# Node pass from feature-major rows, more places for finished rows, and a moved share of scatters in a two-layer graph network

**Trace summary.** One profiled execution on the slowest core, in us unless ns is written; L12 is line 12 of the kernel. 1 busy time (PEld: TensorE's weight loads), 2 busy tenths in 40 slices (PEclk: granted clock), 3 DMA queues, 4 the chain that ended last, 5 costly groups with the idle time before them and its releaser, 6 DMA issues. The chain is left out here.

```text
span 3478.1 us, 49454 instructions
## 1 busy us (share of the span) xinstructions
PE 2805.5 (81%) x13076; PEld 1449.9 (42%) x13076; DVE 2770.3 (80%) x4488; ACT 1693.0 (49%) x3638; POOL 2154.2 (62%) x1964
## 2 busy tenths in 40 slices
PE   5776888888888887996899996567666388888887
PEld 0002344545445555442344442344443244445454
DVE  8994788898888876564466665999998499999997
ACT  5664555555555541442455553333333366666665
POOL 6777777777777774777000001888887775555555
PEclk9998988898898975998899998887887789898988
DMA  7784233232333322642333333666666344444442
GB/s 223 247 250 125 82 88 88 87 91 87 88 88 90 86 61 64 193 129 87 102 109 110 110 110 98 194 202 199 199 202 191 99 143 137 137 136 136 141 131 81
DMA packets 351673, 453.83 MB, mean 130 GB/s; under 512 B 84215, under 2 KB 185318, under 8 KB 351466
## 3 DMA queue, kind: packets, MB, share of 16 engines
q10 hardware_dynamic: 166014, 258.72, 23.0%
q1 hardware_dynamic: 122732, 133.74, 12.0%
q0 software_dynamic: 62720, 58.88, 7.4%
HBM read 287.97 MB, written 168.59 MB: 131 GB/s over the span
## 5 line engine op out<-in xcount | busy, mean ns | idle before, releaser
L462 POOL DMA_INDIRECT Gr<-in_x,gidx x784 | 837.5, 1068 | 257.7 <-issue 231.0
L1426 POOL DMA_INDIRECT Gr<-y_rows,gidx x392 | 494.7, 1262 | 614.0 <-DMA gidx<-in_src_groups 494.8
L1437 POOL DMA_INDIRECT out_rows<-Oe,sidx x392 | 427.3, 1090 | 273.4 <-ACT Oe L1501 178.4
L1119 ACT ACTIVATE R<-ps,b1c 128x512 f32<-128x512 f32 x294 | 202.1, 690 | 348.8 <-PE ps L1230 333.3
L1230 PE MATMUL ps<-XT,w 64*128 64x512 f32 x1176 | 293.8, 618 | 0.0
L1219 PE MATMUL ps<-R,w 128*64 128x512 f32 x1176 | 286.4, 608 | 1.2 <-ACT R L1119 0.7
L1168 DVE TENSOR_SCALAR R<-ps,b1c 128x512 f32<-128x512 f32 x294 | 220.6, 751 | 82.2 <-PE ps L1230 77.0
L1082 POOL DMA_INDIRECT z_rows<-late,late_idx x208 | 202.3, 972 | 106.7 <-issue 65.8
L778 DVE TENSOR_TENSOR_SCAN GM<-ps,GM,X_nodes 128x512 f32<-128x512 f32 x194 | 246.7, 1276 | 9.3 <-DVE X_nodes L828 7.0
L578 PE MATMUL ps<-HT,wlr 128*128 128x512 f32 x392 | 234.4, 729 | 21.6 <-ACT HH L665 19.6
L563 PEld LDWEIGHTS ps<-wfq,GM 128*128 128x128 f32 x1568 | 235.4, 238 | 15.0 <-issue 14.7
(11 more groups left out here) (226 smaller groups left out, 6744.8 us busy)
## 6 DMA issues: line engine op xcount, KB each, us to landing
X_nodes<-in_x ACTq DMA_DIRECT2D x196, 256.0 KB, 3.2
X_edges<-x_ends ACTq DMA_DIRECT2D x196, 256.0 KB, 2.8
z_rows<-hn ACTq DMA_DIRECT2D x98, 256.0 KB, 2.1
x_ends<-Gr SPq DMA_DIRECT2D x98, 256.0 KB, 2.3
Zt<-z_rows SPq DMA_DIRECT2D x98, 256.0 KB
y_rows<-Y SPq DMA_DIRECT2D x98, 256.0 KB
Y_nodes<-y_rows ACTq DMA_DIRECT2D x98, 256.0 KB, 3.1
out_rows<-On ACTq DMA_DIRECT2D x98, 256.0 KB
```

Of the source, the lines that this page charges most:

```text
L462: eng.indirect_dma_start(out=Gr[:, t.slot(), 2 * g + side, :], out_offset=None, in_=a["x"], in_offset=bass.IndirectOffsetOnAxis(ap=gidx[:, ...
L1119: eng.activation(R[:, t.slot(1, 2), 0, k], pH[2 * k][:, :], ACT.Relu, bias=b1c[:, k:k + 1]).then_inc(relu_a, 1)
L1426: eng.indirect_dma_start(out=Gr[:, i % RING, g, :], out_offset=None, in_=y_rows, in_offset=bass.IndirectOffsetOnAxis(ap=gidx[:, EU - 1 - i ...
L1437: eng.indirect_dma_start(out=out, out_offset=bass.IndirectOffsetOnAxis(ap=sidx[:, i, g:g + 1], axis=0), in_=Oe[:, i % RING, g, :], in_offs ...
```

**Old kernel.**

| | before |
|---|---|
| time, median of 3 (us) | 3469.36 (3466.82 to 3469.38) |
| the profiled execution's own time (us) | 3479.84 |
| its span (us) | 3478.1 |
| TensorE busy, share of the span | 2805.5 us, 81% |
| VectorE busy | 2770.3 us, 80% |
| ScalarE busy | 1693.0 us, 49% |
| GpSimd busy | 2154.2 us, 62% |

**Computes.**

```python
h = relu(ln(x))
g = gatv2(h, src, dst)                 # attention over edges, four heads, summed into receivers
z = h + g
z1 = bn(z, gamma1, beta1)
y = z1 + relu(z1 @ W1 + b1) @ W2 + b2
x = x + bn(y, gamma2, beta2)
h = relu(ln(x))
hh, Q, K, V = split(h @ W + b)
eta = sigmoid(Q[dst] + K[src] + edge_attr @ We + be)
out = x + hh + segment_sum(eta * V[src], dst)
```

**Change tried.**

`EARLY_UNITS` goes from 46 to 53. Stage three stores, beside `y_rows`, its feature-major tile as `y_cols` (not turned). In the last stage's node pass ScalarE loads `y_cols` one step ahead and applies the batch norm in place with a scale and a bias per partition (`col2`); TensorE turns the result into PSUM; VectorE adds `x` from there in one operation, where it had a product and two additions. The edge pass's finished rows `Oe` get 24 places, where they had 4.

```diff
--- before.py
+++ after.py
@@ -35,7 +35,7 @@
 GROUPS = 4
 UNIT = P * GROUPS
 RING = 4
-EARLY_UNITS = 46
+EARLY_UNITS = 53
 FAR = float(1 << 22)
 EPS = 1e-5
 NEG_SLOPE = 0.2
@@ -124,6 +124,7 @@
     z_rows = dram("z_rows", (NP, D))
     x_ends = dram("x_ends", (EU, P, 2 * GROUPS * D))
     y_rows = dram("y_rows", (NP, D))
+    y_cols = dram("y_cols", (NT, P, 512))
     yd_rows = dram("yd_rows", (EU, P, GROUPS * D))
     ys_rows = dram("ys_rows", (EU, P, GROUPS * D))
     o_rows = dram("o_rows", (EU, P, GROUPS * D))
...
@@ -1060,6 +1062,7 @@
                                           Y[:, t.slot(4)].rearrange("p (u f) -> p u f", u=2)
                                           ).then_inc(y_stored[t.slot(4)], 16)
                         else:
+                            eng.dma_start(y_cols[i - ET], YT[:, t.slot(4)]).then_inc(cols_stored[t.slot(4)], 16)
                             eng.dma_start(tiles(y_rows)[i - ET], Y[:, t.slot(4)]
                                           ).then_inc(y_stored[t.slot(4)], 16)
 
@@ -1070,6 +1073,7 @@
                 eng.wait_ge(back_stored, 32)
                 for s in range(RING):
                     eng.wait_ge(y_stored[s], 16 * len(range(s, TT, RING)))
+                    eng.wait_ge(cols_stored[(ET + s) % RING], 16 * len(range(s, NT, RING)))
 
             @block.gpsimd
             def _(eng):
@@ -1150,6 +1154,7 @@
                         await_unit(eng, xt_ready, t, 2)
                         if n >= RING:
                             eng.wait_ge(yy_ready, n - RING + 1)
+                            eng.wait_ge(cols_stored[s], 16 * (n // RING))
                         await_free(eng, rows_out, t, 2)
                         o, x1, ff = YT[:, s], XT[:, s], pY[t.slot(2, 2)][:, :]
                         if n < 0:
@@ -1299,10 +1304,14 @@
             SP = sb(c, "SP", [D, 2, UNIT])
             GT = sb(c, "GT", [D, 2, UNIT])
             AG = sb(c, "AG", [P, RING, UNIT])
-            Oe = sb(c, "Oe", [P, RING, GROUPS, D])
+            HELD_OUT = 24
+            Oe = sb(c, "Oe", [P, HELD_OUT, GROUPS, D])
             fold2 = sb(c, "fold2", [1, 2, D])
+            fold2t = sb(c, "fold2t", [1, 2, 2, D])
+            col2 = sb(c, "col2", [P, 2])
             pT, pE, pV, pO = ps[0:2], ps[2:4], ps[4:6], ps[6:8]
             pS, pD = ps[0], ps[1]
+            pY = ps[2:4]
 
             chain = sem(c, "chain4")
             var_ready = sem(c, "var_ready4")
...
@@ -1436,10 +1444,10 @@
                     for g in range(GROUPS):
                         eng.indirect_dma_start(
                             out=out, out_offset=bass.IndirectOffsetOnAxis(ap=sidx[:, i, g:g + 1], axis=0),
-                            in_=Oe[:, i % RING, g, :], in_offset=None, bounds_check=last_row,
-                            oob_is_err=False).then_inc(scattered[i % RING], 16)
-                for s in range(RING):
-                    eng.wait_ge(scattered[s], 16 * GROUPS * len(range(s, EU, RING)))
+                            in_=Oe[:, i % HELD_OUT, g, :], in_offset=None, bounds_check=last_row,
+                            oob_is_err=False).then_inc(scattered[i % HELD_OUT], 16)
+                for s in range(HELD_OUT):
+                    eng.wait_ge(scattered[s], 16 * GROUPS * len(range(s, EU, HELD_OUT)))
 
             @block.scalar
             def _(eng):
@@ -1463,12 +1471,21 @@
                 eng.wait_ge(fold_rstd_ready, 1)
                 eng.activation(st[:, 8], st[:, 7], ACT.Exp, scale=-0.5).then_inc(fold_rstd_ready, 1)
 
+                def load(t, lag):
+                    await_free(eng, n_.xf_ready, t, lag)
+                    for dst, src in ((n_.Y, y_cols), (n_.X, tiles(a["x"]))):
+                        eng.dma_start(dst[:, t.slot(lag)].rearrange("p j d -> p (j d)"),
+                                      src[t.unit(lag)]).then_inc(n_.loaded[t.slot(lag)], 16)
+
                 def nodes(t):
+                    if t.first(0):
+                        load(t, 0)
+                    if t.has(-1, NT):
+                        load(t, -1)
                     if t.has(0, NT):
-                        await_free(eng, n_.v2_ready, t, 0)
-                        for dst, src in ((n_.X, a["x"]), (n_.Y, y_rows)):
-                            eng.dma_start(dst[:, t.slot()].rearrange("p j d -> p (j d)"),
-                                          tiles(src)[t.unit()]).then_inc(n_.loaded[t.slot()], 16)
+                        y = n_.Y[:, t.slot()].rearrange("p j d -> p (j d)")
+                        await_slot(eng, n_.loaded, t, 0, 32)
+                        eng.activation(y, y, ACT.Identity, bias=col2[:, 1:2], scale=col2[:, 0:1]).then_inc(y_scaled, 1)
                     if t.has(4, NT):
                         await_unit(eng, turned, t, 4)
                         await_free(eng, proj_ready, t, 4)
@@ -1497,8 +1514,10 @@
                         mm.then_inc(x2_ready, 1)
                     if t.has(7, EU):
                         await_unit(eng, out_ready, t, 7)
-                        await_slot_free(eng, scattered, t, 7, 16 * GROUPS)
-                        eng.activation(Oe[:, t.slot(7)].rearrange("p g d -> p (g d)"),
+                        u = t.unit(7)
+                        if u >= HELD_OUT:
+                            eng.wait_ge(scattered[u % HELD_OUT], 16 * GROUPS * (u // HELD_OUT))
+                        eng.activation(Oe[:, u % HELD_OUT].rearrange("p g d -> p (g d)"),
                                        pO[t.slot(7, 2)][:, 0:GROUPS * D], ACT.Copy).then_inc(oe_ready, 1)
                     if t.has(0, EU):
                         i, s = t.unit(), t.slot()
...
@@ -1561,8 +1581,11 @@
                 eng.memset(live[:], 1.0).then_inc(live_ready, 1)
                 eng.wait_ge(fold_rstd_ready, 2)
                 fold_shift(link, eng, st, st[:, 8], vec2[:, 0], vec2[:, 1], off2[:, :], fold2[:, 0], fold2[:, 1])
+                for q in range(2):
+                    link(eng.tensor_copy(fold2t[:, :, q], fold2[:, :, :]))
                 eng.sem_inc(folded, 1)
                 eng.wait_ge(spread, 1)
+                eng.tensor_copy(col2[:, :], pO[1][:, 0:2]).then_inc(col2_ready, 1)
                 link(eng.tensor_copy(sc2b[:, :], pO[0][:, 0:D]))
                 link(eng.tensor_copy(sh2b[:, :], pO[0][:, D:2 * D]))
                 eng.wait_ge(w_zeroed, ZEROED - 1)
@@ -1579,20 +1602,18 @@
                 eng.tensor_copy(live[:, :, 1], last[:, :, :]).then_inc(live_ready, 1)
 
                 def nodes(t):
-                    if t.has(2, NT):
-                        await_slot(eng, n_.loaded, t, 2, 32)
-                        if not t.first(2):
-                            await_unit(eng, n_.v2_ready, t, 3)
-                        eng.tensor_tensor(n_.v1[:, :, :], n_.Y[:, t.slot(2)],
-                                          sc2b[:, :].unsqueeze(1).to_broadcast([P, ROWS, D]),
-                                          ALU.mult).then_inc(n_.v1_ready, 1)
                     if t.has(6, NT):
                         await_unit(eng, proj_ready, t, 6)
                         await_slot_free(eng, rows_stored, t, 6)
                         eng.tensor_tensor(On[:, t.slot(6)], n_.xf[:, t.slot(6)].rearrange("p j d -> p (j d)"),
                                           pO[t.slot(6, 2)][:, :], ALU.add).then_inc(on_ready, 1)
                     if t.has(2, NT):
-                        plus_x(eng, t, n_)
+                        await_slot(eng, n_.loaded, t, 2, 32)
+                        await_unit(eng, y_turned, t, 2)
+                        await_free(eng, on_ready, t, 2)
+                        eng.tensor_tensor(n_.xf[:, t.slot(2)].rearrange("p j d -> p (j d)"),
+                                          n_.X[:, t.slot(2)].rearrange("p j d -> p (j d)"),
+                                          pY[t.slot(2, 2)][:, :], ALU.add).then_inc(n_.xf_ready, 1)
                     if t.has(4, NT):
                         await_unit(eng, n_.rstd_ready, t, 4)
                         await_unit(eng, n_.xc_ready, t, 4)
@@ -1602,11 +1623,9 @@
                             in1=n_.rstd[:, t.slot(4)].unsqueeze(2).to_broadcast([P, ROWS, D]),
                             op0=ALU.max, op1=ALU.mult).then_inc(n_.h_ready, 1)
                     if t.has(2, NT):
-                        plus_shift(eng, t, n_)
+                        row_sums(eng, t, n_)
                     if t.has(3, NT):
                         sum_squares(eng, t, n_)
-                    if t.has(2, NT):
-                        row_sums(eng, t, n_)
                     if t.has(2, NT):
                         center(eng, t, n_)
 
@@ -1676,11 +1695,23 @@
 
                 eng.wait_ge(folded, 1)
                 eng.matmul(pO[0][:, 0:2 * D], ones[0:1, :], fold2[:, :, :].rearrange("o k d -> o (k d)"),
-                           start=True, stop=True).then_inc(spread, 1)
+                           start=True, stop=True)
+                for k in range(2):
```

(24 more changed lines are left out.)

**After the run.** Change in run time: -4.8%.

The changed kernel takes 3302.76 us (median of 4, 3299.37 to 3304.61) against 3469.37 us (4 runs): ratio 0.9516, 95% interval 0.9499 to 0.9532, so 167 us less.

The account below looks back on a forecast made before the run. VectorE was taken as the node pass's limit, with TensorE and ScalarE near it holding the step at 4.2 us; 69 + 40 + 22 = 131 us saved gave 3338 us, range 3293 to 3385.

Parts of the forecast that it names:

- the three mechanisms: Last stage's node pass 69 us saved, edge pass stall 40 us, scatters moved from stage three to stage one 22 us.
- a sum of 131: Whole kernel: 69 us from node pass, 40 from edge pass and 22 from stages one and three, 131 us saved.
- both halves: Last stage: shorter node pass saves 69 us; 24 places let edges run through the remaining gathering, saving about 40 us.
- the size of the node step: Last stage's node pass: 4.2 us a tile in place of 4.88, though VectorE alone would need 3.7.
- That margin: Node pass: step taken as 4.2 us, since three engines waiting for each other within a step will not reach 3.7.
- The saving in the node pass: Last stage's node pass: 98 x 0.7 = 69 us saved.
- ScalarE: Node pass: gets a 128x512 pass of about 0.63 us; with its three DMA issues comes near 3.7 us a tile.
- The stall of the edge pass: Around 2775 us, edges starve with 4 places before the first scatter; about 40 us, all gone with 24 places.
- Stages one and three: Moving 7 units takes 36 us out of stage three, adds about 12 to stage one; 22 us left after a remainder.
- The rival, TensorE at its lower clock through the node pass (3595 us),: Node pass: TensorE gets only its lower clock, 6.8 us a tile, 188 us more, less 62: 3595 us; slower 0.03.

**Why the prediction was right, and where it was off.**

The forecast was 3338 us with a range of 3293 to 3385; measured were 3302.76 us. The direction and the three mechanisms held and the time lay in the range, but the sizes did not: the gain was 167 us against a sum of 131.

- *Main cause: a shorter node pass that can reach the end.* VectorE, which was full before and is full after, has six operations a node tile where it had eight, and the node pass went from 493 to 381 us. With one VectorE operation per tile put back the time rose by 62 us to 3364.51 us. The gain lands only because finished edge rows have 24 places: with 4 places and all else of the change the kernel took 3409.07 us, 106 us more, since GpSimd's program has no scatter before its last gather and VectorE then stood still for 109 us. The places alone, on the old node pass, gave 46 us, and everything but the places 58; both together gave 165 (all three against the 3467.34 us of the kernel before that was measured beside these runs). The prediction had both halves and knew that the edges must run through the remaining gathers.
- *The step that failed: the size of the node step.* The prediction computed 6 x 0.61 = 3.7 us a tile for VectorE and then took 4.2 us, because three nearly full engines that wait for each other would not reach 3.7. That margin was the miss: the step measured 3.78 us, and VectorE idled 0.1 us of it. The prediction took TensorE's old time, 3.3 us a tile at a clock of 0.85, added 0.7 for the new turns and got 4.0 us, "unless its clock rises with the load". It rose: from 2200 to 2500 us TensorE was busy 42 to 43 of every 50 us and the granted clock stood at its upper level (1.00, 2.4 GHz), where it was 0.82 in the mean from 2200 to 2600 us before. TensorE needed about 43.28 x 3.78 / 50 = 3.3 us a tile. The Trainium skill ("TensorE: Matmul & The Clock Gate", Part 1: The HAM clock gate) describes a clock that follows the activity of TensorE between two levels; the two node passes agree with it. Busy time alone does not tell the clock in these runs, though: with one VectorE operation put back TensorE was busy 36.2 of 50 us at 1.00, where before the change it was busy 36.3 of 50 us at 0.76 in one stretch, with a third fewer matmuls. The saving in the node pass, put at 69 us, measured 112 (109 with the longer preparation of the stage).
- *ScalarE.* It was put near 3.7 us a tile with its three DMA issues; it was busy 2.4 us and took 0.78 more to issue the two loads. Its new pass, the scaling, was put at 0.63 us and took 0.81, and the loads of `y` took 3.7 us to land, longer than the old 3.1. Neither counted: the loads are issued one step ahead, and the 1.2 us a tile that ScalarE is not busy ahead of the scaling, with those issues in them, lie inside VectorE's step.
- *The stall of the edge pass*, when its 4 places were full. Put at 40 us from a half-empty window, it was one wait of VectorE of 46.0 us; the edge pass shrank by 51. The list of waits would have given the size directly.
- *Stages one and three*, the seven units of scatters moved between them. Expected 22 us; the last stage starts 17 us earlier in the trace, and with 46 early units put back the time was 21 us longer. Stage three gave the 36 us that were counted (36.5), but stage one grew by 19 us where 12 were taken: it now ends 12.6 us after its last scatter starts, and that tail had been hidden behind TensorE's work and was left out of the sum.
- *The rival, TensorE at its lower clock through the node pass (3595 us),* did not happen: the granted clock was 1.00 from 2200 to 2500 us.

**What to carry to other kernels.**

When one engine is full, count its operations times the pitch that the trace shows, and give other engines the work they have room for; a margin for engines waiting on each other needs evidence, and here, with the loads issued a step ahead, it was not spent. Then follow the saved time to the next resource in order: a shorter pass ahead of a queue that starts late buys only as many units as there are places to hold their results. After this change VectorE is full in the edge pass too (49 to 50 of 50 us from 2700 to 2800), and GpSimd is close behind it as the next limit: its 392 last scatters waited only 17.9 us for finished rows, where they waited 178.4 us before (before, then after; total, times, longest):

```profile
POOL out_rows L1437 <- ACT Oe L1501: 178.4, 81, 4.8
...
POOL out_rows L1445 <- ACT Oe L1520: 17.9, 11, 4.8
```

**What the runs showed of the hardware that was not expected.**

GpSimd's gathers got faster in the node pass though DMA was busier (share 0.85 in place of 0.64). They have two lengths, 1.01 and about 1.50 us, and the timeline of the changed kernel shows which get the long one (VectorE, then GpSimd, 2403.9 to 2407.6 us):

```profile
2403.89 0.69 DVE L1621 SCALAR_TENSOR_TENSOR hn_s<-xc_nodes,rstd_nodes 128x512 f32<-128x512 f32 x1
...
2405.68 0.68 DVE L1389 SCALAR_TENSOR_TENSOR xc_nodes<-s_nodes,xf_nodes 128x512 f32<-128x512 f32 x1
...
2407.07 0.69 DVE L1614 TENSOR_TENSOR xf_nodes<-X_nodes,ps 128x512 f32<-128x512 f32 x1
```

```profile
2403.93 1.53 POOL L1434 DMA_INDIRECT Gr<-y_rows,gidx  x1 [0.30 <-issue]
2405.77 1.48 POOL L1434 DMA_INDIRECT Gr<-y_rows,gidx  x1 [0.31 <-issue]
2407.55 1.01 POOL L1434 DMA_INDIRECT Gr<-y_rows,gidx  x1 [0.30 <-issue]
```

The two that begin just as VectorE starts an operation with both inputs in SBUF are long; the one that begins beside an operation with one input in PSUM is short. It is so throughout: of the gathers from 2200 to 2500 us, all 80 that begin during an operation with two SBUF inputs take 1.47 to 1.53 us, and the others 1.01 or 1.02. Before the change five of eight VectorE operations had two SBUF inputs and a gather took 1.336 us in the mean; in the change it is two of six and 1.209 us; with one reduction, which has a single input, added to each tile of the change it is two of seven and 1.154 us. The Trainium skill ("SBUF — State Buffer", section "Who interferes with whom") says that a VectorE instruction with two SBUF inputs contends with GpSimd instructions that read SBUF, and one with at most one such input, outside the two-port modes, does not; the numbers here agree. No run changed the operands alone, so the cause is argued and not shown. GpSimd's first scatter came 55 us earlier (2714 us in place of 2769): 17 from the earlier start of the stage and 38 from the gathers, which took 456.6 us in all in place of 494.7.
